# Expert gates multiplied into x ahead of the linear half, placed between the masks, instead of a second product per tile

### What does this kernel compute?

```python
# attention: 16 heads of 8 channels, causal, sparsemax in place of softmax
att = sparsemax(mask(q @ k.T / sqrt(8)))      # max(z - tau, 0), tau per row
x = layernorm(x + (att @ v) @ w_proj + b_proj)

# feed-forward: one shared expert and 8 routed ones, two of them chosen per token
scores = softmax(x @ router_w)                # [tokens, 8]
_, sel = top_k(scores + expert_bias, 2)
def swiglu(x, w1, w2, w3): return silu(x @ w1) * (x @ w3) @ w2
out = swiglu(x, sw1, sw2, sw3) + sum(scores[:, e] * swiglu(x, w1[e], w2[e], w3[e]) for e in sel)
x = layernorm(x + out)
```

### What does the change do?

The gate no longer multiplies `hid`. GpSimd multiplies x by it in a step of its own (`gate_x`), in place in the gate's buffer, and the matmul with `wv` reads that; the matmul with `wu` still reads x. Sixteen such steps of a batch are placed from the 19th step on in the previous iteration's attention, between the masks. The transposed x has two buffers, since it is now read one iteration longer. Thirteen steps of the experts are placed ahead of `count_short`, by a count, where a model of the engines' times decided before; the routing starts while the experts run, and two of its steps, not one, go with each attention step. The scratch of two rarely used steps moves into other buffers (not shown).

```diff
@@ -25,9 +25,12 @@
 NJ = NE + 1
 HALF = T // 2
 TILES = 2 * NJ
+TOGETHER = 1
+GATED = 2 * NE // TOGETHER
 LAG = 2
 SLACK = -0.1
-EARLY = 2.2
+BEFORE_COUNT = 13
+GATES_LOADED = 18
 TAU_LATENCY = 8.1
 TRANSPOSED_WAIT = 0.58
 RELU = 0.65
...
@@ -77,7 +80,7 @@
     SCORES_PE, SCORES_DVE = 0.054, 0.13
     SCORES_PE0, SCORES_DVE0 = 0.05, 0.307
     TIMES_V = (0.92, 0.92, 0.43)
-    EXPERT_POOL = 1.4
+    EXPERT_POOL = 0.95
 
     def __init__(self):
         self.items = []
...
@@ -165,6 +168,11 @@
             yield add("route", b, step)
         yield add("turn_gates", b)
 
+    def gate_inputs(b):
+
+        for i in range(GATED):
+            yield add("gate_x", b, i)
+
     def experts(b):
 
         for j in range(TILES + LAG):
...
@@ -200,9 +208,10 @@
 
         if s != B:
             expert = experts(o)
+        chosen, projected, gated = choose(f), project(p), gate_inputs(f)
         if o and s < B:
-            while order.pe < order.dve - EARLY and next(expert, True) is None:
-                pass
+            for _ in range(BEFORE_COUNT):
+                next(expert, None)
         add("count_short", b)
         order.pe = max(order.pe, order.dve)
         add("residual", f)
...
@@ -214,19 +223,22 @@
         order.pe = max(order.pe, order.dve)
         add("turn_tau", b)
         tau_sent = order.pe + TAU_LATENCY
+        add("scale_x1", f)
+        n = 0
         for _ in expert:
             order.fill()
-        add("scale_x1", f)
+            n += 1
+            if n > 4 and s < B - 1:
+                next(chosen, None)
         add("pad_v", b)
         add("load_residual", b)
         add("bias_residual", b)
         while b and c and order.pe < tau_sent and order.row < ROWSETS:
             order.scores()
+            next(chosen, None)
         order.fill()
 
         add("copy_out", o)
-        chosen, projected = choose(f), project(p)
-        order.before_sort = chosen
         if s == B - 1:
 
             add("turn_out", o)
...
@@ -239,6 +251,8 @@
                     add("scale_out", o)
                 next(chosen, None)
                 if next(chosen, True):
+                    next(gated, None)
+                    next(gated, None)
                     next(expert, None)
         else:
             for n, _ in enumerate(attention(b)):
...
@@ -251,11 +265,15 @@
                     add("scale_out", o)
                 if n > 6 and n % 5 == 0:
                     next(projected, None)
-                if n > 3:
-                    next(chosen, None)
+                next(chosen, None)
+                next(chosen, None)
+                if n >= GATES_LOADED and n % 10 not in (4, 8):
+                    next(gated, None)
         for _ in projected:
             pass
         for _ in chosen:
+            pass
+        for _ in gated:
             pass
         order.scores(ROWSETS)
         add("copy_y", b)
...
@@ -354,7 +370,7 @@
         rstd = sb("rstd", [P, QT])
 
         x1 = [sb(f"x1_{i}", [P, QT, C]) for i in range(3)]
-        x1_t = sb("x1_t", [P, T])
+        x1_t = [sb(f"x1_t{i}", [P, T]) for i in range(2)]
         score = sb("score", [P, QT, NE])
         biased = sb("biased", [P, QT, NE])
         equal = sb("equal", [P, QT, NE])
...
@@ -433,8 +449,7 @@
         gate_loaded = [sem(f"gate_loaded{i}") for i in range(2)]
         up_ready = sem("up_ready")
         up_act = sem("up_act")
-        gate_step = sem("gate_step")
-        product_ready = sem("product_ready")
+        x_gated = sem("x_gated")
         hid_ready = sem("hid_ready")
         down_done = sem("down_done")
         o_copied = sem("o_copied")
...
@@ -546,7 +561,7 @@
                 rows = QT * NE
                 sp.dma_start(gates_dram[b.n * rows:(b.n + 1) * rows, :], g_t[:]).then_inc(gates_stored, 16)
                 sp.wait_ge(gates_stored, 16 * b.n + 16)
-                sp.wait_ge(hid_ready, TILES * b.n)
+                sp.wait_ge(up_ready, TILES * b.n)
                 for i in range(2):
                     size = rows // 2 * P
                     src = bass.AP(gates_dram.tensor, (2 * b.n + i) * size, [[0, P], [1, size]])
...
@@ -656,32 +671,30 @@
                 one_over_deviation(b, f_norm_step, f_moments, f_shifted, f_minus_mean, f_var_shifted, f_rstd,
                                    f_rstd_ready)
 
+            def gate_x(b, i):
+
+                half, e = i * TOGETHER // NE, i * TOGETHER % NE
+                if i == 0:
+                    pool.wait_ge(x1_copied, b.n + 1)
+                if e == 0:
+                    pool.wait_ge(gate_loaded[half], 16 * b.n + 16)
+                g4 = gate[half][:, :, e:e + TOGETHER, :]
+                xs = x1_t[b.p][:, half * HALF:(half + 1) * HALF].rearrange("p (t n) -> p t n", n=P)
+                nc.gpsimd.tensor_tensor(g4, g4, xs.unsqueeze(2).broadcast_to([P, QT // 2, TOGETHER, P]), ALU.mult
+                                        ).then_inc(x_gated, 1)
+
             def up(b, j):
-                half, k, h = j // NJ, j % NJ, hid[j % (LAG + 1)]
                 if b.n < B - 2:
                     pool.wait_ge(up_act, 2 * TILES * b.n + 2 * j + 2)
 
                     if b.n or j > LAG:
                         pool.wait_ge(down_done, TILES * b.n + j - LAG)
-                    product = nc.gpsimd.tensor_tensor(h[:], silu[j % 2][:], lin[j % 2][:], ALU.mult)
-                    product.then_inc(gate_step if k else hid_ready, 1)
-                    if k:
-                        pool.wait_ge(gate_step, 2 * NE * b.n + half * NE + k)
-                else:
-
-                    pool.wait_ge(product_ready, TILES * (b.n - (B - 2)) + j + 1)
-                    if k == 0:
-                        pool.wait_ge(hid_ready, TILES * b.n + j)
-                        pool.sem_inc(hid_ready, 1)
-                if k:
-                    if k == 1:
-                        pool.wait_ge(gate_loaded[half], 16 * b.n + 16)
-                    h3 = h[:].rearrange("p (t n) -> p t n", n=P)
-                    nc.gpsimd.tensor_tensor(h3, h3, gate[half][:, :, k - 1, :], ALU.mult).then_inc(hid_ready, 1)
+                    nc.gpsimd.tensor_tensor(hid[j % (LAG + 1)][:], silu[j % 2][:], lin[j % 2][:], ALU.mult
+                                            ).then_inc(hid_ready, 1)
 
             each(pool, dict(project_qk=project_qk, second_parts=second_parts, turn_tau=turn_tau,
                             pad_v=pad_v, bias_residual=bias_residual, mask=mask, residual=residual, sum_out=sum_out,
-                            up=up))
+                            gate_x=gate_x, up=up))
 
         @block.tensor
         def _(pe):
...
@@ -809,7 +822,7 @@
             def logits(b):
                 pe.wait_ge(x1_copied, b.n + 1)
                 for t in range(QT):
-                    last = nc.tensor.matmul(misc[:, t * NE:(t + 1) * NE], x1_t[:, t * P:(t + 1) * P], rw[:],
+                    last = nc.tensor.matmul(misc[:, t * NE:(t + 1) * NE], x1_t[b.p][:, t * P:(t + 1) * P], rw[:],
                                             start=True, stop=True)
                 last.then_inc(logits_ready, 1)
...
@@ -831,9 +844,14 @@
                 if j > 1:
                     pe.wait_ge(up_act, 2 * TILES * b.n + 2 * j - 2)
                 bank = banks_of_experts(b)[j % 2]
-                xs = x1_t[:, half * HALF:(half + 1) * HALF]
+                xs = x1_t[b.p][:, half * HALF:(half + 1) * HALF]
                 nc.tensor.matmul(bank[:, 0:HALF], wu[:, k, :], xs, start=True, stop=True)
-                nc.tensor.matmul(bank[:, HALF:T], wv[:, k, :], xs, start=True, stop=True).then_inc(up_ready, 1)
+                lin_ps = bank[:, HALF:T]
+                if k:
+                    pe.wait_ge(x_gated, GATED * b.n + (half * NE + k - 1) // TOGETHER + 1)
+                    xs = gate[half][:, :, k - 1, :]
+                    lin_ps = lin_ps.rearrange("p (t n) -> p t n", n=P)
+                nc.tensor.matmul(lin_ps, wv[:, k, :], xs, start=True, stop=True).then_inc(up_ready, 1)
 
             def down(b, j):
                 half, k = j // NJ, j % NJ
...
@@ -915,8 +933,9 @@
 
             def turn_x1(b):
                 act.wait_ge(x1_turned, b.n + 1)
-                act.wait_ge(up_ready, TILES * b.n)
-                nc.scalar.copy(x1_t[:], misc[:]).then_inc(x1_copied, 1)
+                if b.n > 1:
+                    act.wait_ge(up_ready, TILES * (b.n - 1))
+                nc.scalar.copy(x1_t[b.p][:], misc[:]).then_inc(x1_copied, 1)
 
             def softmax(b):
                 act.wait_ge(route_step, ROUTE * b.n + 2)
...
@@ -1173,7 +1192,7 @@
                     dve.wait_ge(up_act, 2 * TILES * b.n + 2 * j + 2)
                     dve.wait_ge(down_done, TILES * b.n + j - LAG)
                     product = nc.vector.tensor_tensor(hid[j % (LAG + 1)][:], silu[j % 2][:], lin[j % 2][:], ALU.mult)
-                    product.then_inc(product_ready, 1)
+                    product.then_inc(hid_ready, 1)
 
```

(6 more changed lines are left out.)

### What did one profiled run look like?

One profiled execution on the slowest core, in us unless ns is written; L12 is line 12 of the kernel. 1 busy time (PEld: TensorE's weight loads), 2 busy tenths in 40 slices (PEclk: granted clock), 3 DMA queues, 4 the chain that ended last, 5 costly groups with the idle time before them and its releaser, 6 DMA issues. The chain is left out here.

```text
span 837.2 us, 12778 instructions
## 1 busy us (share of the span) xinstructions
PE 613.8 (73%) x3776; PEld 354.9 (42%) x3781; DVE 622.1 (74%) x2537; ACT 374.3 (45%) x817; POOL 403.5 (48%) x555
## 2 busy tenths in 40 slices
PE   3472199359875997689778977897649876699585
PEld 1230044125443643464356435643436344365264
DVE  7499678995895789888996899688948898321232
ACT  2200037215732585257534753476315742576443
POOL 4200024221467635974488447844756249744223
PEclk9955559756989999999999998999989999999777
DMA  6320000210230003200330023002300020030020
GB/s 178 102 89 0 0 28 2 83 47 14 87 121 8 16 27 130 84 18 26 112 103 17 27 102 113 17 14 102 114 1 16 14 102 0 16 114 1 0 114 13
DMA packets 41626, 45.51 MB, mean 54 GB/s; under 512 B 4560, under 2 KB 39504, under 8 KB 39504
## 3 DMA queue, kind: packets, MB, share of 16 engines
q1 hardware_dynamic: 41552, 44.65, 16.0%
HBM read 23.14 MB, written 2.23 MB: 30 GB/s over the span
## 5 line engine op out<-in xcount | busy, mean ns | idle before, releaser
L993 DVE MAX8 top<-s_ps 128x8 f32<-128x64 f32 (+4 forms) x1920 | 312.8, 237 | 75.4 <-PE s_ps L728 73.8
L909 ACT ACTIVATE p_t<-t_ps 128x512 f32<-128x512 f32 x320 | 181.1, 596 | 85.8 <-PE t_ps L774 81.2
L726 PE MATMUL s_ps<-k_st,q_st 72*128 72x128 bf16 (+3 forms) x512 | 152.5, 339 | 31.2 <-DVE top L993 15.7
L637 POOL TENSOR_SCALAR_AFFINE_SELECT p_t<-p_t 128x512 f32<-128x512 f32 x128 | 98.2, 781 | 148.5 <-ACT p_t L909 143.4
L774 PE MATMUL t_ps<-q_st,k_st 75*128 75x384 bf16 (+3 forms) x512 | 123.5, 316 | 13.3 <-ACT p_t L909 10.5
L680 POOL TENSOR_TENSOR hid<-hid,gate 128x256 f32<-128x256 f32 x128 | 109.9, 859 | 44.0 <-DVE hid L1175 23.7
L666 POOL TENSOR_TENSOR hid<-silu,lin 128x256 f32<-128x256 f32 x108 | 100.5, 931 | 43.5 <-ACT lin L937 42.8
L728 PE MATMUL s_ps<-mask_q,ident 128*128 128x128 bf16 x512 | 114.4, 241 | 0.0
L787 PE MATMUL y_ps<-p_t,v_pad 128*32 128x512 f32 (+3 forms) x1024 | 95.4, 471 | 18.5 <-POOL p_t L637 18.4
L726 PEld LDWEIGHTS s_ps<-k_st,q_st 72*128 72x128 bf16 x512 | 52.7, 104 | 120.6 <-DVE top L993 83.2
L844 PE MATMUL t_ps<-hid,wd 128*128 128x256 f32 x216 | 71.9, 415 | 41.8 <-POOL hid L680 41.1
(11 more groups left out here) (143 smaller groups left out, 996.5 us busy)
## 6 DMA issues: line engine op xcount, KB each, us to landing
gate<-gates_t SPq DMA_DIRECT2D x16, 1024.0 KB, 5.6
q_st<-parts SPq DMA_DIRECT2D x72, 128.0 KB
k_st<-parts SPq DMA_DIRECT2D x72, 128.0 KB
x_in<-in_L_attn_x SPq DMA_DIRECT2D x8, 256.0 KB, 2.8
x_res<-in_L_attn_x SPq DMA_DIRECT2D x8, 256.0 KB, 3.0
out<-f_summed SPq DMA_DIRECT2D x8, 256.0 KB, 2.2
wu<-in_L_ffn_w SPq DMA_DIRECT2D x1, 512.0 KB, 5.7
wv<-in_L_ffn_w SPq DMA_DIRECT2D x1, 512.0 KB, 6.6
```

Of the source, the lines that this page charges most:

```text
L637: last = nc.gpsimd.affine_select(out=on_diagonal, in_=on_diagonal, compare_op=ALU.is_ge, fill=0.0, base=0, pattern=[[0, 4], [1, P]], chann ...
L726: nc.tensor.matmul(bank[:, 0:w], q_st[p][0:KROWS, h * T + qt * P:h * T + qt * P + P], k_st[p][0:KROWS, h * T:h * T + w], start=True, stop= ...
L909: nc.scalar.activation(dst, src, ACT.Relu).then_inc(p_ready, 1)
L993: last = nc.vector.max(top[:, r, k, :], s_ps[(b.n * ROWSETS + r) % SBANKS][:, k:w:count])
```

### What were the times without the change?

| | before |
|---|---|
| median of 3 runs | 846.92 us (842.58 to 847.13) |
| time of the profiled execution | 839.22 us |
| span of the profile | 837.2 us |
| TensorE matmuls (PE) busy | 613.8 us, 73% |
| TensorE weight loads (PEld) busy | 354.9 us, 42% |
| VectorE (DVE) busy | 622.1 us, 74% |
| ScalarE (ACT) busy | 374.3 us, 45% |
| GpSimd (POOL) busy | 403.5 us, 48% |

### What did the forecast say?

The prediction took GpSimd to bound the experts during VectorE's sort and TensorE the stretch behind it. Saving 18 us (3 in each of 6 iterations), less 1.5 to 2 at the end, gave about 16 saved: 830 us, range 812 to 847.

### Faster or slower?

The kernel now needs 1.3% more time.

The changed kernel takes 854.14 us (median of 8 runs, 849.87 to 859.56), the kernel before beside it 845.73 us (8 runs, 839.96 to 847.13). The ratio is 1.0127, with a 95% interval of 1.0098 to 1.0155: slower by about 11 us by the ratio, where the two medians lie 8.4 us apart. The profiled execution took 852.78 us and has a span of 851.0 us.

A forecast was written before the change was run, and what follows sets the result against it.

The forecast's parts named there:

- What removing the second product does: Expert tiles in the sort: limited by one product and TensorE's matmul pairs, about 1.3 us; about 13 steps fit, not 9.
- That the gate products cost next to nothing in the attention: Attention: 16 gate products, 11.7 us a batch, fall where GpSimd mostly waits for ScalarE; a mask delayed under 1 us occasionally.
- the gain in each of 6 iterations: Stretch behind the sort: 3 us kept of some 5 us, as VectorE nears its limit later in the attention; 18 us.
- My step from 5 us of TensorE work: Behind the sort, where TensorE bounds: four tiles, some 5 us of its work, leave; `count_short` and the attention move up.
- The strongest way to the other side: Gate products ahead of masks wait for the gates' transfer, stalling 4 us in each of 7 iterations: 855 us; slower by over 0.5%, 0.11.
- The end of the kernel: Last batch: first gate products come before the linear matmul, behind the same 10.56 us wait for the gates; 1.5 to 2 us more.

The follow-up runs named there:

- a second edit: Changed kernel: no routing step with the score rows of the first such wait (iteration 1); timed only together with the last-attention edit, 847.63 us.

### Why was the prediction wrong?

I forecast 830 us, faster; the kernel got slower, 854.14 us for 845.73.

**What removing the second product does was right, and its size too low.** I said that a tile in the sort would come every 1.3 us instead of 2.27, and that `count_short` and the attention would move up. The changed kernel shows 1.30 us a tile, `count_short` 0.75 us behind the sort instead of 3.4, and 14.5 to 16.2 us from the sort's end to the attention instead of 19.0 to 21.2. With the second product left out and nothing else changed, the kernel took 812.7 us, against 841.66 beside it: the removal is worth 29 us, where I took 18. In the profiles five of the seven stretches from one sort's start to the next became 2.8 to 5.1 us shorter, 20.3 us together, where I took 3 us in each of six; the one from the last sort to the end became 6.7 us shorter, where I had counted no gain. The tiles leave the stretch behind the sort because they are faster: the list before had 12 expert steps ahead of `count_short` already, of which GpSimd got through 7 to 9 in the sort of a middle iteration, and the new count puts 13 there.

**That the gate products cost next to nothing in the attention was right.** With them left out of the changed kernel it took 853.65 us, against 854.14; the intervals leave room for some 4 us.

**The step that failed was to read the rest of the diff as carrying no cost.** I set the gain in each of 6 iterations at 3 us and took off 1.5 to 2 us at the end; of the earlier routing the sum held nothing. The gate products start at the 19th attention step, and the routing that makes the gates, spread over the 5th to the 29th step before, is done by the 12th now. The main cause of the loss is this reordered list. With no gate product in either, the order of before took 812.7 us and the changed order 853.65: 41 us, which take back the 29 us and 12 more. Two parts were told apart:

- The earlier and denser routing makes about 23 of the 41 us (the intervals leave some 8 us either way): with the routing put back in the changed order, and the wait for the gates moved from GpSimd to TensorE, the time fell from 853.65 to 830.6 us. Two routing steps at each attention step from the first on, instead of one from the fifth on, and nothing else, brought it to 858.96. The earlier routing put into the kernel before by itself cost 42 us in the fastest of four runs, so its price is not the same in every order. The routing is a chain of short dependent steps over VectorE, ScalarE and TensorE. Each engine takes its work in order, so a step that stands in the list before its input is ready holds up all that is behind it. In the changed kernel, in the third of the seven stretches from one sort's start to the next, ScalarE shows it:

```profile
287.31 0.60 ACT L927 ACTIVATE p_t<-t_ps 128x512 f32<-128x512 f32 x1 [0.77 <-PE t_ps L787]
287.92 1.28 ACT L942 ACT_TABLE_LOAD   x1
289.88 0.23 ACT L942 ACTIVATE score<-score 128x32 f32<-128x32 f32 x1 [0.68 <-DVE score L1150]
290.02 3.57 ACT L927 ACTIVATE p_t<-t_ps 128x512 f32<-128x512 f32 x6
```

  and TensorE after it, first waiting for a relu, then at half its clock (the eight matmuls of the last line take 1.06 us at full clock); that the one brings the other is read from their order in time:

```profile
290.65 0.39 PE L787 MATMUL t_ps<-q_st,k_st 75*128 75x384 bf16 x2 [0.67 <-ACT p_t L927]
...
292.82 1.94 PE L800 MATMUL y_ps<-p_t,v_pad 128*32 128x512 f32 x8
```

  From that stretch on the five attentions, each from its first transposed score to the next sort, have a granted clock of 0.82, 0.92, 1.00, 0.92 and 0.92 there, where before all five have 1.00. The clock is not all of it: at 1.00 the stretch still takes 42.09 us for 38.07, with 189 MAX8 in it for 177 and the packed routing steps between them. With the routing put back it takes 40.35 us at 1.00, with 194 MAX8, so the score rows alone do not explain it. In the second stretch the loop over an empty list of experts issues most of the routing ahead of the attention, whose first score comes 19.1 us behind the sort for 13.6; that stretch loses 5.4 us in the changed kernel, and in the two runs without gate products it falls from 84.8 to 77.9 us when the routing is put back, 2 us of which are the clock (0.74 there for 0.70 before, where the stretch took 80.0).
- The other 18 us lie between that run and the order of before: one expert step more ahead of `count_short`, the shorter time that `schedule()` assumes for an expert's work on GpSimd (0.95 us for 1.4), and where the gates are waited for. They were not timed apart. The traces of the two runs show three things. Thirteen MAX8 of score rows that had been done behind the sort moved into the attention stretch, which went from 38.07 to 40.35 us. The stretch behind the sort became 2.0 us shorter for it at the same clock (13.83 us for 15.79 at 1.00), so the two about cancel; in the two iterations ahead of that its clock was 0.70 and 0.71 for 0.90, and it gained nothing (16.89 and 16.77 us for 16.71 and 16.73). And the stretch from the last sort to the end became 8.8 us longer, with TensorE standing 1.89 and 3.77 us for the gates' transfer in it. My step from 5 us of TensorE work that leave the stretch behind the sort to time saved was sound where only the product was taken out (16.73 us for 21.23, the attention still at 38.07); what it left out is that the new list hands work on to the attention.

**The strongest way to the other side was named, and too small a part.** I gave 855 us for masks that stall behind GpSimd's wait for the gates in each of 7 iterations. The total came out there by another cause: GpSimd waited for that transfer only twice, 17.0 us in all, and once with masks behind it, for 8.39 us in the last attention. With experts and gate products held back there until its 13th step, and a second edit that moved little, the kernel took 847.63 us for 854.14; 3.5 us of that lie in the stretch from the last sort to the end.

**The end of the kernel was mis-sized.** I took 1.5 to 2 us more for the last batch, as its linear matmul now waits for a gate product. From the first gate product to the end 32.0 us passed before (805.25 to 837.2) and 36.2 us after (814.82 to 851.0). TensorE's timeline after:

```profile
815.60 1.22 PE L854 MATMUL s_ps<-gate,wv 128*128 128x256 f32 x2 [4.67 <-POOL gate L683]
816.61 1.06 PE L848 MATMUL s_ps<-x_t,wu 128*128 128x256 f32 x2
...
821.58 0.59 PE L848 MATMUL s_ps<-x_t,wu 128*128 128x256 f32 x2
```

TensorE has done all that it may ahead of the gates and waits; the pairs that follow start 0.85 us apart instead of 0.43 until 821.58, at half the clock. Seven pairs take 6.0 us (815.60 to 821.58) where at 0.43 us they would take 3.0.

### What carries over to other kernels?

Where every engine takes its work in order from one list, cost each line that moves in the list, not only the work that is added or removed: here the removed product was worth 29 us, the moved product nothing that the runs could tell, and the rest of the reordering, the routing above all, 41. A chain of short dependent steps across engines wants room between its steps; packed, it stops each engine at the head of its queue. And when work leaves a stretch, ask what had been riding along with it, and where that goes. Compare two stretches at the same granted clock before you say that one did not get shorter.

### What did the hardware show unexpectedly?

- TensorE's granted clock fell to 0.50 within attentions that had little idle time. With two routing steps at a time the five attentions from the third stretch on all have a wait of 1.51 us, and about there 3.4 to 17.1 us at 0.50 begin. In the changed kernel the same wait of 0.67 us stands in all five, and the clock was at 0.50 for 17.1, 6.8, 0, 6.8 and 6.8 us; the kernel before has waits of 0.87 to 1.58 us in each of the five, at other places, and stays at 1.00. So the length of one wait does not decide it, and what does isn't shown. One attention of the changed kernel has 0.82 as its mean, and took 46.2 us, where another at full clock took 42.1. The two levels are those that the Trainium skill gives in "TensorE: Matmul & The Clock Gate", Part 1, 1.2 and 2.4 GHz; pairs of 0.38 and 0.61 us, and eight matmuls of 1.06 and 1.94 us, agree with that.
- The table load ahead of the routing's exponential took 1.28 us in each of the traces read for it. The Trainium skill's "ScalarE: Activation LUTs", "What ACT_TABLE_LOAD costs", states about 1283 ns, and the trace agrees. With one routing step at a time no wait of TensorE over 0.4 us follows in the next 4 us; with two, where the exponential then waits for VectorE, TensorE waits 1.51 us.
- GpSimd's product of 128 x 256 took 0.73 us outside VectorE's sort, and 1.05 to 1.18 us in most of it before the change; the sort itself took 27.4 to 29.0 us there with experts beside it, and 22.1 and 23.1 us without them.
